# Destination one-hots of five edge chunks in one comparison instead of five

**Profiler page.** How to read it: one execution, slowest core, us unless ns; L and a number is a source line. 1 busy time by engine, 2 the same in 40 slices (tenths; PEclk the granted TensorE clock), 3 DMA queues, 4 the chain that set the end, 5 groups by cost and what they waited for, 6 DMA issues and landing times.

```text
span 2148.1 us, 25397 instructions
## 1 busy us (share of the span) xinstructions
PE 2094.6 (98%) x9595; PEld 1699.3 (79%) x9595; DVE 1012.3 (47%) x1369; ACT 359.4 (17%) x367; POOL 124.2 (6%) x73
## 2 busy tenths in 40 slices
PE   4999998999999999999999999999999999999998
PEld 4888887777777777777777777777777777778777
DVE  7954667444444444444444444444444444444444
ACT  2233224111111111111111111111111111111111
POOL 2025442000000000000000000000000000000000
PEclk9999998999999999999999999999999999999999
DMA  4002221222221222222122222212222221122210
GB/s 135 21 32 72 74 79 40 79 79 78 78 71 67 77 78 78 78 78 74 65 76 78 78 78 78 76 64 76 78 78 78 78 78 63 74 78 78 78 39 24
DMA packets 26371, 153.50 MB, mean 71 GB/s; under 512 B 3365, under 2 KB 3490, under 8 KB 9066
## 3 DMA queue, kind: packets, MB, share of 16 engines
q1 hardware_dynamic: 26346, 153.16, 20.3%
HBM read 151.87 MB, written 1.28 MB: 71 GB/s over the span
## 4 chain that ended last, share of the span: by engine, by line
PE 95%; DVE 3%; DMA 1%; ACT 1%; issue 0%; DVEq 0%; SPq 0%; ACTq 0%
PE psum L1174 30%; PE psum L1173 30%; PE psum L1175 30%; PE psum L1376 3%; PE psum L1234 2%; DMA h<-x 1%; PE psum L1195 1%; DVE work L804 1%; DVE r_lo L782 0%; DVE bn L809 0%; DVE h L819 0%; DVE attn L1105 0%; DVE attn L1104 0%; DVE h L1068 0%; ACT xm L632 0%
## 5 line engine op out<-in xcount | busy, mean ns | idle before, releaser
L1174 PE MATMUL psum<-w_hi,r_lo 128*125 128x512 f32 x2760 | 1091.6, 395 | 0.0
L1173 PE MATMUL psum<-w_hi,r_hi 128*125 128x512 f32 x2760 | 1087.8, 394 | 1.4 <-DVE r_lo L782 0.9
L1175 PE MATMUL psum<-w_lo,r_hi 128*125 128x512 f32 x2760 | 1088.5, 394 | 0.0
L1127 DVE SCALAR_TENSOR_TENSOR h<-psum,attn,h 125x512 f32<-125x512 f32 x635 | 475.9, 750 | 864.2 <-PE psum L1175 864.2
L1173 PEld LDWEIGHTS psum<-w_hi,r_hi 128*125 128x125 f32 x2760 | 513.8, 186 | 132.2 <-DVE r_lo L782 1.1
L1175 PEld LDWEIGHTS psum<-w_lo,r_hi 128*125 128x125 f32 x2760 | 511.8, 185 | 127.2
L1174 PEld LDWEIGHTS psum<-w_hi,r_lo 128*125 128x125 f32 x2760 | 512.0, 186 | 127.0
L763 ACT ACTIVATE w_hi<-raw 128x2048 fp32r<-128x2048 f32 x124 | 237.7, 1917 | 1480.0 <-PE psum L1175 1480.0
L782 DVE TENSOR_TENSOR w_lo<-raw,w_hi 128x2048 fp32r<-128x2048 f32 x126 | 288.8, 2292 | 136.7 <-ACT w_hi L763 134.1
L1234 PE MATMUL psum<-work 125*125 125x128 bf16 x525 | 49.1, 247 | 20.8 <-DVE work L804 20.8
L497 POOL TENSOR_TENSOR w_lo<-raw,w_hi 128x2048 fp32r<-128x2048 f32 x13 | 59.7, 4596 | 148.7 <-ACT w_hi L581 148.7
(11 more groups left out here) (168 smaller groups left out, 519.8 us busy)
## 6 DMA issues: line engine op xcount, KB each, us to landing
raw<-L_ffn_value_weight SPq DMA_DIRECT2D x128, 1024.0 KB, 4.8
raw<-L_mix_w_qkv SPq DMA_DIRECT2D x3, 1024.0 KB, 16.2
raw<-L_gnn_Wr_t SPq DMA_DIRECT2D x3, 1024.0 KB, 7.6
raw<-L_gnn_Wl_t SPq DMA_DIRECT2D x3, 1024.0 KB, 5.0
h<-x SPq DMA_DIRECT2D x5, 250.0 KB
xm<-x SPq DMA_DIRECT2D x1, 1250.0 KB
out<-xm SPq DMA_DIRECT2D x5, 250.0 KB
raw<-L_mix_w_out SPq DMA_DIRECT2D x1, 1024.0 KB, 5.1
```

The lines of the kernel that those rows point to most:

```text
L1127: dve.scalar_tensor_tensor(out=h[:, t, :], in0=expert_bank(t)[0:TP, :], scalar=attn_t[:, t, bass.ds(expert, 1)], in1=h[:, t, :], op0=ALU.m ...
L1173: pe.matmul(dest, lhs[0], rhs[0], start=start, stop=False, **more)
L1174: pe.matmul(dest, lhs[1], rhs[0], start=False, stop=False, **more)
L1175: return pe.matmul(dest, lhs[0], rhs[1], start=False, stop=stop, **more)
```

**Timings so far.**

- median of 3 runs: 2151.37 us (2150.53 to 2153.82)
- profiled execution, span: 2148.1 us
- TensorE matmul busy (PE): 2094.6 us, 98%
- weight load busy (PEld): 1699.3 us, 79%
- VectorE busy (DVE): 1012.3 us, 47%
- ScalarE busy (ACT): 359.4 us, 17%
- GpSimd busy (POOL): 124.2 us, 6%
- chain that ended last: PE 95%, DVE 3%, DMA 1%, ACT 1%

**Computes.**

```python
msg = h[src]
s = jax.ops.segment_sum(msg, dst, num_segments=N_NODES)
cnt = jax.ops.segment_sum(jnp.ones((src.shape[0], 1), h.dtype), dst, num_segments=N_NODES)
agg = s / jnp.maximum(cnt, 1.0)
```

**Change tried.** The loop still makes the source one-hots chunk by chunk. The destination one-hots of the five chunks are made behind them by one comparison over all five slots, with the iota's block broadcast over the slots and the five edge columns broadcast over the 128 positions. That one instruction raises `onehots_ready` by five.

```diff
-            def onehots(chunk, slot, tile):
+            def onehots(chunk, slot):
 
                 dve.tensor_scalar(onehot[0:TP, slot, 0, :], iota[0:TP, :], edge[:, 0, bass.ds(chunk, 1)], None,
                                   ALU.is_equal)
+
+            def dst_onehots(group, tile):
+
                 at = slice(tile * OHW, (tile + 1) * OHW)
-                dve.tensor_scalar(onehot[0:TP, slot, 1, at], iota[0:TP, at], edge[:, 1, bass.ds(chunk, 1)], None,
-                                  ALU.is_equal).then_inc(onehots_ready, 1)
+                dve.tensor_tensor(onehot[0:TP, :, 1, at], iota[0:TP, at].unsqueeze(1).to_broadcast([TP, OHR, OHW]),
+                                  edge[:, 1, bass.ds(group * OHR, OHR)].unsqueeze(2).to_broadcast([TP, OHR, OHW]),
+                                  ALU.is_equal).then_inc(onehots_ready, OHR)
...
                     for u in range(OHR):
                         dve.wait_ge(slots_free, so_far + (u + 1))
-                        onehots(g * OHR + u, u, b)
+                        onehots(g * OHR + u, u)
+                    dst_onehots(g, b)
                     dve.reg_add(built, built, OHR)
```

**Outcome.** New time over old: 1.0138, so slower.

The changed kernel takes 2183.35 us, the median of four runs (2178.11 to 2185.31), against 2152.6 us for the kernel before, timed beside it. The ratio is 1.0138 with a 95% interval of 1.0123 to 1.0154: 30.8 us slower.

What follows compares the result with a forecast made beforehand. VectorE was taken to set the counting loops' pace before the change, with TensorE the later path; 15 us of group transitions, 7 us of loop ends and 5 us of lower clock led to 2178 us, within 2164 to 2200.

Steps and rivals of the forecast that it cites:

- VectorE's own work: Counting loops: five starts of 0.16 us saved, one 0.81 us comparison added, so unchanged at about 2.3 us a group.
- The turns: Counting loops: VectorE and TensorE nearly serial, 3.2 us a group against 2.3; sixteen transitions at 0.9 us, 15 us.
- matmul ends and signals: Within a group's 3.2 us: about 0.3 us on top of five chunks' TensorE time.
- Each loop was to end 1.5 us later: Ends of the five loops: five chunks instead of one remain after the last comparison, 7 us in all.
- The lower clock: TensorE in the loops: longer gaps may keep chunks at the lower clock, 0.30 us each; 5 us added.
- the loss would reach the end: Whole kernel: TensorE is the later path throughout, so the 22 us should reach the end.
- The way to not slower: Wide comparison at 0.30 us a start, stalls about 8 us, absorbed elsewhere: 2150 us; faster 0.03, within 0.2% 0.05.
- turns and ends: Counting loops: transitions between groups, 15 us, and later loop ends, 7 us; together the forecast's 22 us.

**Why the prediction was right, and where its sum was off.**

The main cause: the five chunks of a group are handed to TensorE together, and the group's five slots are all the slots there are, so VectorE's comparisons and TensorE's matmuls overlap only in part, and a group takes 3.24 us instead of 2.3. With the destinations made by two wide comparisons per group, behind two sources and behind three, the kernel took 2157.29 us against 2183.35, and 2153.09 before the change; with five narrow comparisons and one signal it took 2181.91. That the number of slots has a part in it is read from VectorE's wait for the first freed slot (0.72 us a group); a kernel with more slots was not run.

Point by point:

- VectorE's own work was forecast to stay about 2.3 us a group, with 0.81 us for the wide comparison. It took 0.82 us, and VectorE was busy 1013.7 us against 1012.3. Right. In the Trainium skill, the page "VectorE: DVE Perf Modes" gives in its section on the TRN2 errata (N + 151)/0.96 ns for a two-tensor addition in f32; for 640 columns that is an estimate of 824 ns, and the trace agrees with a mean of 818, for a comparison whose first operand is int16.
- The turns were forecast at 3.2 us a group instead of 2.3; the trace shows 3.24 (from 90.95 to 94.19 us). The 0.3 us put in it for matmul ends and signals measured 0.33 (from the first matmul of a group at 91.83 us to the next source comparison at 92.50, less 0.34 for the chunk). Each loop was to end 1.5 us later: the last comparison of the third loop ends at 95.01 us and its last matmul at 96.97, 1.96 us, where the first loop before needed 0.57 (36.15 to 36.72), so 1.4 us. Sixteen turns at 0.94 and five ends at 1.4 make 22 us. As a sum that is probably too high: the fourth and fifth loops, at the full pace in both kernels, grew by 2.7 and 3.0 us from the end of one loop to the end of the next, where three turns and one end make 4.2.
- The lower clock was the term that was mis-sized: 5 us forecast, and at least 8.8 us measured, the time that came back with matmuls of zeros in TensorE's gaps (2174.52 us, still 21.4 above the kernel before), although 21 of the 105 chunk visits still ran at the low pace (0.64 instead of 0.34 us). The forecast priced only additional slow chunks in the loops. Those are 16 more (35 against 19), times 0.30 us, 4.8 us. But before the change a slow chunk cost about 0.18 us (0.64 against VectorE's 0.46), and now it costs the full 0.30; by these paces an estimate for the loops is 35 x 0.30 less 19 x 0.18, 7.1 us. In the profiled execution the clock was low behind the loops as well, 0.92 and 0.82 where it had been 1.00 and 0.91, and that stage grew by 4.3 us (from 60.9 to 65.1 us between the first matmul behind the loops' stage and the first matmul of the sums; with the gaps filled it took 60.1 us). With five narrow comparisons and one signal that stage took 60.8 us, and 60 chunk visits in the loops were slow instead.
- That the loss would reach the end was right: from the first comparison to the first matmul of the sums the kernel lost 30.3 us, and the whole span 32.1. Nothing behind had slack to take it up, since TensorE is busy 96% of the span.
- The way to not slower, a wide comparison as fast per column as the one against a single scalar column (0.30 us from start to start for 640 columns), did not come about: the wide one took 0.74 us from its start to the next (94.19 to 94.93 us), and the five narrow ones 0.80.

So the mechanism and the direction held. That 2183.35 us lies so near the 2178 forecast is partly luck: of the 30.3 us lost up to the sums about 11 are the lower clock by the estimate above (7.1 in the loops, 4.3 behind them), which leaves about 19 for turns and ends. The forecast had 5 and 22, one too low and the other too high.

**What to carry to other kernels.**

Merging small instructions of a producer saves only starts, and here it saved almost nothing (0.74 us against 5 x 0.16 us); what it can take away is the moment at which the consumer may begin. Before merging, lay one group of producer and consumer side by side: if the merged signal covers as many pieces as there are buffers, the two durations overlap only in part (here 3.24 us a group, with 2.3 us of VectorE's work and 1.7 of TensorE's). Two merged parts per group kept the overlap here (2.28 us a group). Buffers for two groups may do the same, which was not run.

**What the runs showed of the hardware.**

- Matmuls that compute nothing made the kernel faster. Put into TensorE's gaps in the loops, 63 of them with 512 columns of zeros each brought 8.8 us: fewer chunks ran at the low pace (21 against 35), and the granted clock behind the loops was back at 1.00 and 0.91, from 0.92 and 0.82. Idle time of TensorE can be paid in matmuls that run later at the lower clock.
- In the first loop of the changed kernel the profile's granted clock reads 1.00 (33.6 to 38.3 us) although a chunk takes 0.64 us; in the window of 62.0 to 66.5 us the same 0.64 us a chunk stands beside 0.50. The pace of a known matmul was the safer reading.
- A narrow destination comparison (128 columns) on VectorE stood still while GpSimd worked on the weights. Both lines are of the kernel before:

```profile
43.77 4.50 POOL L497 TENSOR_TENSOR w_lo<-raw,w_hi 128x2048 fp32r<-128x2048 f32 x1 [31.66 <-ACT w_hi L581]
43.81 4.51 DVE L804 TENSOR_SCALAR work<-iota,edge 125x128 bf16<-125x128 int16 x1
```

The comparison took 4.51 us instead of 0.25, and ended within 0.1 us of GpSimd's instruction. A second one took 4.55 us at 59.07 us. That is why the mean of the narrow comparisons of before, 329 ns, lies so far above the usual 247. In the changed kernel two such stalls fell on source comparisons (the longest 4.68 us), so they neither came nor went with the change. The page "SBUF — State Buffer" of the Trainium skill says in its section "SBUF: two separate sides" that VectorE, in its two-port modes, and GpSimd share a port pair which the instruction that starts first holds to its end, the other being blocked; the two lines agree, GpSimd's starting 0.04 us earlier.
